# GpSimd's b_ff2 adds behind VectorE's LN2 scaling, first FF weights in runs of 512 columns

## The edit

ScalarE scales the eight chunks of the first 512 tokens behind tiles 9 to 14 in place of 11 to 14. FF1's first weights are loaded before the last six `bo` adds, without waiting for the seventh attention tile, and both first weight loads are split in two, each half moving runs of 512 columns. GpSimd starts the `b_ff2` adds only when VectorE has done its last `v_h2` operation. (The repeated wait for row 15 has no effect: the helper drops a wait that has been passed.)

```diff
     d_S = [dsig("S%d" % k, ev) for k, ev in enumerate((
-        ("wv", "wn0"), ("wq", "f2_0", "wg0"), ("wo", "f1_0"), ("wu0",), ("wd",)))]
+        ("wv", "wn0"), ("wq", "f2_0a", "f2_0", "wg0"), ("wo", "f1_0a", "f1_0"), ("wu0",), ("wd",)))]
...
             attn_ln(i)
-            if 11 <= i < 15:
-                scale_h2(0, 2 * i - 22)
-                scale_h2(0, 2 * i - 21)
+            for c in {9: (0,), 10: (1,), 11: (2,), 12: (3,), 13: (4, 5), 14: (6, 7)}.get(i, ()):
+                scale_h2(0, c)
         for c in range(4):
             scale_h2(1, c)
...
+        def load_short(slot, src, row, name):
+
+            runs = lambda a: a.rearrange("p (c x n) -> p c x n", x=2, n=512)
+            for x in range(2):
+                e.dma_start(runs(S[slot][:, :])[:, :, x, :],
+                            runs(src[row * 128:(row + 1) * 128, :])[:, :, x, :]
+                            ).then_inc(*d_S[slot](name + ("a" if x == 0 else "")))
...
             add_bo(i)
         gp.wait_ge(*p_cw.at(7))
         gp.wait_ge(*d_row[15].at("xc"))
+        gp.wait_ge(*d_row[15].at("xc"))
+        load_short(2, f1_d, 0, "f1_0")
         for i in range(10, 16):
             add_bo(i)
-        gp.wait_ge(*p_o.at(6))
-        load(2, f1_d, 0, "f1_0")
         gp.wait_ge(*p_o.at(15))
-        load(1, f2_d, 0, "f2_0")
+        load_short(1, f2_d, 0, "f2_0")
+        gp.wait_ge(*v_h2.at(7))
         for i in range(16):
             add_bff2(i)
         gp.wait_ge(*d_row[15].at("h2"))
```

## The computation

```python
# attention layer
h = layer_norm(x, ln1_g, ln1_b)
q, k, v = heads(h @ wq), heads(h @ wk), heads(h @ wv)
q = softmax(q * scale, axis=-1)
k = softmax(k * scale, axis=-2)
context = einsum('bhnd,bhne->bhde', k, v)
attn = einsum('bhnd,bhde->bhne', q, context)
x = x + merge(attn) @ wo + bo
h = layer_norm(x, ln2_g, ln2_b)                      # "LN2"
x = x + gelu(h @ w_ff1 + b_ff1) @ w_ff2 + b_ff2
x1 = layernorm(x0 + x @ w_d + b_d)                   # x0: the input
# second network
y = layernorm(x1 + (silu(x1 @ wg.T) * (x1 @ wu.T)) @ wd.T)
```

## The kernel as it stood

| what | number |
|---|---|
| profiled execution, time | 1356.66 us |
| its span (slowest core, core 1) | 1355.1 us |
| spans of cores 0, 2 to 7 | 1336.4, 1335.1, 1338.7, 1337.9, 1334.4, 1334.1, 1336.2 us |
| granted TensorE clock, core 1 / the others | 0.990 / 0.995 to 0.998 |
| PE, DVE, ACT, POOL busy (core 1) | 96%, 69%, 33%, 51% |
| share of PE in the chain that ended last | 90%, DVE 6% |

### Its profile

How to read it: one execution, slowest core, us unless ns; L and a number is a source line. 1 busy time by engine, 2 the same in 40 slices (tenths; PEclk the granted TensorE clock), 3 DMA queues, 4 the chain that set the end, 5 groups by cost and what they waited for, 6 DMA issues and landing times.

```text
span 1355.1 us, 18812 instructions; the slowest of 8 cores (1334.1 to 1355.1 us)
## 1 busy us (share of the span) xinstructions
PE 1304.2 (96%) x6204; PEld 595.1 (44%) x6204; DVE 941.0 (69%) x1208; ACT 452.3 (33%) x800; POOL 686.1 (51%) x503
## 2 busy tenths in 40 slices
PE   6999999999949999999999999999999999999996
PEld 5444444454413444444444444444444444444442
DVE  6757875356892237887777767754678888987777
ACT  5723332214643412222222235530221222343224
POOL 0034332227094014545545426537487888777853
PEclk9999999999979999999999999999999999999999
DMA  9683551477848002464755359955022222233203
GB/s 218 167 163 86 109 110 39 76 158 218 153 81 141 0 0 32 68 109 73 125 94 93 62 145 198 217 135 176 1 94 94 94 93 94 88 113 116 90 32 125
DMA packets 141615, 145.01 MB, mean 107 GB/s; under 512 B 93264, under 2 KB 126288, under 8 KB 137552
## 3 DMA queue, kind: packets, MB, share of 16 engines
q1 hardware_dynamic: 125152, 97.34, 27.2%
q0 software_dynamic: 16080, 46.14, 18.7%
q10 hardware_dynamic: 288, 0.33, 0.1%
HBM read 152.70 MB, written 8.39 MB: 119 GB/s over the span
## 4 chain that ended last, share of the span: by engine, by line
PE 90%; DVE 6%; DMA 2%; issue 1%; ACT 1%; DVEq 0%; SPq 0%; ACTq 0%; POOLq 0%
PE PS L702 28%; PE PS L738 12%; PE PS L730 9%; PE PS L532 6%; PE PS L561 5%; PE PS L674 4%; PE PS L630 4%; PE PS L692 4%; PE PS L659 4%; PE PS L546 4%; PE PS L645 3%; DVE T L1374 3%; PE PS L574 2%; PE PS L712 2%; DVE HT L1029 1%
## 5 line engine op out<-in xcount | busy, mean ns | idle before, releaser
L738 PE MATMUL PS<-F,GB 128*128 128x512 bf16 x768 | 181.3, 379 | 1.5 <-ACT GB L1571 1.1
L1160 DVE TENSOR_TENSOR R<-R,PS 128x1024 f32<-128x1024 f32 (+1 forms) x118 | 118.3, 1018 | 58.1 <-PE PS L738 57.8
L730 PE MATMUL PS<-WN,GB 128*128 128x512 bf16 x576 | 136.1, 379 | 0.0
L1838 POOL TENSOR_TENSOR FX<-F 128x512 bf16<-128x512 bf16 x24 | 27.6, 1152 | 213.8 <-PE PS L702 128.9
L1793 POOL TENSOR_TENSOR acc<-acc,Ering 128x1024 f32<-128x1024 f32 x31 | 66.2, 2136 | 109.4 <-ACT Ering L1498 107.2
L738 PEld LDWEIGHTS PS<-F,GB 128*128 128x128 bf16 x768 | 71.6, 97 | 98.3 <-issue 23.1
L532 PE MATMUL PS<-S,HT 128*128 128x512 bf16 x448 | 101.6, 379 | 0.7 <-DVE HT L1029 0.5
L1616 ACT ACTIVATE qc<-PS 128x1024 f32<-128x1024 f32 x40 | 41.0, 1024 | 169.7 <-PE PS L702 169.7
L1137 DVE SCALAR_TENSOR_TENSOR R<-PS,R 128x1024 f32<-128x1024 f32 x74 | 90.4, 1221 | 4.3 <-PE PS L730 0.6
L730 PEld LDWEIGHTS PS<-WN,GB 128*128 128x128 bf16 x576 | 54.6, 98 | 70.0 <-issue 10.4
L645 PE MATMUL PS<-T,S 128*128 128x512 bf16 x256 | 59.4, 393 | 22.0 <-DVE T L1374 19.1
(11 more groups left out here) (201 smaller groups left out, 2700.1 us busy)
## 6 DMA issues: line engine op xcount, KB each, us to landing
F<-wff POOLq DMA_DIRECT2D x24, 1024.0 KB, 12.0
WG<-wgT SPq DMA_DIRECT2D x10, 1024.0 KB, 8.0
WU<-wuT SPq DMA_DIRECT2D x10, 1024.0 KB, 10.3
WN<-wdT SPq DMA_DIRECT2D x10, 1024.0 KB, 5.3
xsA<-xkv SPq DMA_DIRECT2D x16, 512.0 KB, 5.7
xsB<-xkv SPq DMA_DIRECT2D x16, 512.0 KB, 4.0
R<-xkv SPq DMA_DIRECT2D x16, 512.0 KB, 7.7
xsD<-xkv SPq DMA_DIRECT2D x16, 512.0 KB, 4.3
```

Source lines behind the costliest of these rows:

```text
L730: mm = e.matmul(bank(hf), gtile(k, hc, t), WN[k % 2][:, hc * 1024 + hf * 512:hc * 1024 + hf * 512 + 512], start=(hc == 0), stop=(hc == 3))
L738: mm = e.matmul(bank(b), gtile(k, hc, t), F2[k % 2][:, hc * 1024 + hf * 512:hc * 1024 + hf * 512 + 512], start=(hc == 0), stop=(hc == 3))
L1160: e.tensor_tensor(rrow(i)[:, cols], rrow(i)[:, cols], bank(b, 2)[:, cols], ALU.add).then_inc(*v_r(f))
```

## Expected

TensorE sets the pace almost everywhere, and the slowest core sets the time. Slowest other core's span 1338.7 - 0.6 + 1.6 (execution over span) = 1339.7, plus a little for another disturbed core: 1341 us, range 1334 to 1354.

## On the chip

Change in run time: -1.6%.

The kernel now takes 1339.21 us (median of 6 runs, lowest 1337.02) against 1359.38 us before (median of 6, lowest 1356.98). The ratio is 0.984, with a 95% interval of 0.981 to 0.987: 1.6% faster.

A forecast was written before the change was run, and what follows sets the result against it.

The forecast's parts named there:

- Core 1 gains 18.8 us, the others almost nothing, and the slowest other core becomes the end: Whole kernel: core 1 loses its 18.81 us FF1 wait for VectorE; the slowest other core's span, 1338.7 us, becomes the end.
- the 1336.3 us forecast for its span: Core 1, first to last instruction: 1355.1 us before, less the 18.8 us gained in FF1, gives 1336.3 us.
- The collision is costly on one core and free on the others: FF1, VectorE's four scalings beside GpSimd's sixteen adds: 35.95 us on core 1, 7.88 us on core 4.
- The allowance for one more disturbed core: Whole time: a little added to the sum of 1339.7 us for another disturbed core, making 1341 us.
- VectorE then needs a microsecond or two: FF1: with the adds held, VectorE's scaling takes a microsecond or two, before TensorE gets to the second 512 tokens.
- The adds end some 4 us later, and the weights behind them load as much later, far ahead of their use: GpSimd in FF1: adds end some 4 us later, next stage's weights load as much later, still far ahead of use.
- ScalarE's spread takes 0.6 us off FF1's first wait of 2.59 us: FF1's start: ScalarE's scaling spread from tile 9 on cuts TensorE's 2.59 us wait for it by 0.6 us.
- The two halves of FF2's first weights land near 396 us, 24 us after their issue, and cost nothing: FF2's first weights: two halves of 12.0 us each, issued near 372 us, land before TensorE wants them near 404 us.

## Looking back

### Why the prediction was right

It forecast 1341 us; the kernel took 1339.21 us, 1.6% less than before, and for the reason it gave.

**The main cause.** The gain comes from GpSimd's wait for VectorE ahead of its `b_ff2` adds. Without it, GpSimd's sixteen adds of 128x1024 f32 (2.3 us each, 36.8 us in all) run beside VectorE's four in-place scalings of 128x512 bf16, and on some cores the first scaling is held until the adds end: 34.48 us on core 1 before the change, 0.41 us each after it. TensorE, which needs the scaling for the second FF1 group, stood idle for 18.81 us on that core, and the time is that of the slowest core. The wait added alone to the kernel before gave a ratio of 0.985; all the rest of the change without the wait gave 1.002; the whole change gives 0.984. With the scaling moved to ScalarE and the adds left in place, the ratio was 0.985 too.

**Core 1 gains 18.8 us, the others almost nothing, and the slowest other core becomes the end.** The order held: from the start of FF1 to the end, the seven other cores took 962.5 us on average before and all eight 961.8 us after, and the slowest span fell from 1355.1 to 1336.2 us. The gain of the held core was put too low: by the same measure core 1 went from 983.9 to 962.6 us, 21.3 us. Of these 18.8 us are the wait, 0.5 us ScalarE's earlier scaling, and 1.1 us that the 64 matmuls behind the wait took 14.9 us in place of 13.8 us, a restart at a lower clock (0.66 granted between 409 and 415 us) that the forecast left out; the rest is open. That the 1336.3 us forecast for its span meets the 1336.2 us measured is luck, as its FF1 began 2.4 us later in the execution after. The time didn't depend on it.

**The collision is costly on one core and free on the others.** Right for the execution that was profiled, too narrow as a rule. In 17 runs of the kernel before, 53 of 136 core spans were over 1350 us, with one to five cores in every run; with the change none of 32 was. If each core is held in 39% of runs, independently of the others, all eight escape in an estimated 0.61^8 = 2% of runs; none of the 17 did. So the gain is there in nearly every run, and not only in one like the profiled execution. The allowance for one more disturbed core, which made 1341 out of 1339.7, was not needed.

**VectorE then needs a microsecond or two.** 1.38 us.

**The adds end some 4 us later, and the weights behind them load as much later, far ahead of their use.** Counted from FF1's start both came 4.3 us later on core 1, and TensorE waited for neither.

**ScalarE's spread takes 0.6 us off FF1's first wait of 2.59 us.** It became 2.05 us, so 0.54 us.

**The two halves of FF2's first weights land near 396 us, 24 us after their issue, and cost nothing.** On core 1 the second landed 19.4 us after its issue at 375.2 us, near 394.6 us, 11 us before FF2 began, and TensorE didn't wait. What wasn't seen is that the issue of two halves holds GpSimd for 1.78 us in place of 0.53 us. Behind the wait for VectorE that costs nothing; with the wait left out it puts the adds' end 1.3 us later against FF1's start, and a held core's span rose from 1356.5 to 1357.8 us.

**What stays open**: what decides whether the first scaling is held through the whole stream or gets in after one add. With the wait left out of the new kernel, in its traced execution seven cores were held and one wasn't, all with the same 1.24 to 1.25 us between the first add's start and the first scaling's. In the kernel before the distance was 2.50 us on core 1, which was held, and on cores 3 and 5, which weren't. But holds are far more frequent in the first of these kernels (63 of 64 core spans) than in the second (53 of 136), so the moment at which the scaling comes may still count; no run varied it alone. What prevents or ends a hold is shown: with gaps of 0.16 us between the adds no core of the traced execution was held (no scaling over 2.6 us, ratio 0.986), and with eight adds in place of sixteen ahead of the scaling the hold was 17.4 us. Open too is what held one core in two runs without a trace: at 1363.4 us with the scaling on ScalarE, and at 1348.9 us with the gaps.

### What to carry to other kernels

When one core of eight is late, compare the same stretch on a core that isn't: the engine that takes 36 us for four operations on one core and 8 us on the other points to the cause before any experiment. Don't let a long run of GpSimd operations without a gap start just ahead of a short VectorE operation that TensorE needs; order it behind, give the operation to ScalarE, or leave gaps (ratios of 0.985, 0.985 and 0.986 here). And a hold that strikes 39% of the cores strikes nearly every run of eight.

### What the runs showed of the hardware

A stream of GpSimd operations can shut out a VectorE operation for as long as it lasts, not only for the operation that runs. The Trainium skill, "SBUF — State Buffer", section "Who interferes with whom", says that GpSimd and VectorE's two-port modes, which `tensor_scalar` can enter, contend for a shared port pair, and that whichever issues first has it for the whole instruction while the other blocks. Two cases here agree: core 4 of the new kernel with its wait taken out, and all cores with gaps between the adds, where no scaling took longer than 2.44 and 2.58 us, about one add. The held cores don't: 34.48 us on core 1 before the change and 35.76 us on core 0 of the new kernel without its wait, through fourteen and fifteen further adds, each of which started after the scaling. There the measurement decides.

The hold also costs clock. The windows of core 0 of the kernel with everything but the wait: stretch, length, busy us (instructions) of PE, PEld, DVE, ACT and POOL, granted clock, DMA share, GB/s.

```profile
389.00:409.00 20.00, 0.39 (x2) 0.00 (x0) 20.00 (x1) 0.31 (x1) 20.00 (x9) 0.56 0.05 6
409.00:415.00 6.00, 4.96 (x12) 1.78 (x13) 2.11 (x4) 1.39 (x2) 3.35 (x5) 0.50 0.75 163
415.00:430.00 15.00, 14.89 (x68) 6.72 (x68) 0.49 (x1) 9.72 (x14) 7.45 (x7) 0.99 1.07 154
```

TensorE, idle for 20 us, restarts at 0.50 of its clock, the 1.2 GHz level, and is back near full in the next stretch. The 64 matmuls of the second FF1 group took from 409.82 to 425.71 us, 15.9 us, where a group without such a wait takes 13.8 us (0.2156 us a matmul): 2.1 us on top of the wait.
